# Attention: second copies on ScalarE, row tiles in another order, the triangle added by VectorE

## The edit

The mask matmul (an identity times the causal triangle, summed into the scores) goes; VectorE adds a float32 triangle to the diagonal block in PSUM ahead of the maxima. The row tiles of a head run in the order 7, 6, 0, 1, 5, 4, 2, 3, and buffers go by step. For tiles of more than four blocks ScalarE copies the second turned part, ahead of its next exponential; VectorE copies the first. Tile 4's five blocks of scores lie one block further in PSUM, so they are made 384 and 256 columns wide instead of 512 and 256. The loop is turned by one step, from 1 to 16; its work in each step keeps its order, and the projections keep their steps.

```diff
     V_CHUNKS = 4
-
-    parts = [[(lo, min(lo + 4, s % TB + 1)) for lo in range(0, s % TB + 1, 4)] for s in range(STEPS)]
+    ROW = (7, 6, 0, 1, 5, 4, 2, 3)
+
+    parts = [[(lo, min(lo + 4, ROW[s % TB] + 1)) for lo in range(0, ROW[s % TB] + 1, 4)] for s in range(STEPS)]
     upto = [sum(len(p) for p in parts[:s + 1]) for s in range(STEPS)]
     UNITS = upto[-1]
+    unit = [(s, n) for s in range(STEPS) for n in range(len(parts[s]))]
+    seconds = [sum(len(p) - 1 for p in parts[:s + 1]) for s in range(STEPS)]
+    SECONDS = seconds[-1]
...
+        def offset(i):
+            return P if i == CH // P else 0
...
             def scores(G, s, head, slot):
 
-                i = s % TB
+                i = ROW[s % TB]
                 t = G * STEPS + s
 
                 pe.wait_ge(y_lo, 2 * head + i // 4 + 1)
                 pe.wait_ge(probs_ready, t + 1)
                 b = sequence(G)
                 n = (i + 1) * P
-                for lo in range(0, n, CH):
-
-                    hi = min(lo + CH, n)
-                    wide = max(hi, lo + 2 * P)
+                o = offset(i)
+                for lo in range(0, o + n, CH):
+
+                    hi = min(lo + CH, o + n)
+                    first = max(lo, o)
+                    wide = max(hi, first + 2 * P)
                     for k, (one, two) in enumerate(PASSES):
-                        pe.matmul(ps_s[:, i % 2, lo:wide], y[:, slot, one, i * P:(i + 1) * P],
-                                  xk[:, b % 2, two, lo:wide], start=(k == 0), stop=(hi < n and k == 2))
-                pe.matmul(ps_s[:, i % 2, i * P:n], ident16[:, :], causal[:, :], start=False, stop=True)\
-                    .then_inc(scores_ready, 1)
+                        last = pe.matmul(ps_s[:, s % 2, first:wide], y[:, slot, one, i * P:(i + 1) * P],
+                                         xk[:, b % 2, two, first - o:wide - o], start=(k == 0), stop=(k == 2))
+                last.then_inc(scores_ready, 1)
...
 
-                    pe.wait_ge(pT_copied, UNITS * G + u + 1)
+                    was, part = unit[u - 2]
+                    round_ = G - (u < 2)
+                    if part == 0:
+                        pe.wait_ge(pT_first, STEPS * round_ + was + 1 + 2)
+                    else:
+                        pe.wait_ge(pT_second, SECONDS * round_ + seconds[was] + 2)
...
                 project_v(0, c)
-            for s in range(2):
+            for s in range(3):
                 scores(0, s, 0, 0)
+            turn(0, 0)
             with pe.Fori(0, B * PAIRS) as G:
-                for s in range(STEPS):
+                for s in range(1, STEPS + 1):
 
                     r = s + 2
                     scores(G + r // STEPS, r % STEPS, 2 * G + r // TB, (r // TB) % 2)
-                    turn(G, s)
-                    if s > 0:
-                        values(G, s - 1)
+                    turn(G + s // STEPS, s % STEPS)
+                    values(G, s - 1)
...
+            def take_turned(G, s):
+
+                act.wait_ge(turned, UNITS * G + upto[s])
+                if len(parts[s]) > 1:
+                    lo, hi = parts[s][1]
+                    u = upto[s] - 1
+                    act.wait_ge(pv_ready, G * STEPS + s + 1)
+                    act.activation(pT[:, s % 2, lo * P:hi * P], ps_t[:, u % 2, 0:(hi - lo) * P], ACT.Copy)\
+                        .then_inc(pT_second, 1)
+
+            take_turned(0, 0)
+            exponentials(0, 2)
             with act.Fori(0, B * PAIRS) as G:
-                for s in range(STEPS):
-
-                    act.wait_ge(turned, UNITS * G + upto[s])
+                for s in range(1, STEPS + 1):
+
+                    take_turned(G + s // STEPS, s % STEPS)
                     exponentials(G + (s + 2) // STEPS, (s + 2) % STEPS)
...
             def maxima(G, s):
 
-                dve.wait_ge(scores_ready, G * STEPS + s + 1)
-                dve.tensor_reduce(neg_max[:, s % 2:s % 2 + 1], ps_s[:, s % 2, 0:(s % TB + 1) * P], AX.X, ALU.max,
+                t = G * STEPS + s
+                i = ROW[s % TB]
+                o = offset(i)
+                diagonal = ps_s[:, s % 2, o + i * P:o + (i + 1) * P]
+                dve.wait_ge(scores_ready, t + 1)
+                dve.tensor_tensor(diagonal, diagonal, causal[:, :], ALU.add).then_inc(masked, 1)
+                dve.wait_ge(masked, t + 1)
+                dve.tensor_reduce(neg_max[:, s % 2:s % 2 + 1], ps_s[:, s % 2, o:o + (i + 1) * P], AX.X, ALU.max,
                                   negate=True).then_inc(max_ready, 1)
...
+            def take_turned(G, s):
+                t = G * STEPS + s
+
+                dve.wait_ge(probs_ready, t + 3)
+                dve.wait_ge(added, t + 1)
+                dve.reciprocal(inv_sum[:, s % 2:s % 2 + 1], row_sum[:, s % 4:s % 4 + 1]).then_inc(inv_ready, 1)
+                lo, hi = parts[s][0]
+                u = upto[s] - len(parts[s])
+
+                dve.wait_ge(turned, UNITS * G + u + 1)
+                dve.wait_ge(pv_ready, t + 1)
+                dve.tensor_copy(pT[:, s % 2, lo * P:hi * P], ps_t[:, u % 2, 0:(hi - lo) * P]).then_inc(pT_first, 1)
+
+            for s in range(3):
                 maxima(0, s)
+            take_turned(0, 0)
             with dve.Fori(0, B * PAIRS) as G:
-                for s in range(STEPS):
-                    t = G * STEPS + s
+                for s in range(1, STEPS + 1):
                     maxima(G + (s + 2) // STEPS, (s + 2) % STEPS)
-
-                    dve.wait_ge(probs_ready, t + 3)
-                    dve.wait_ge(added, t + 1)
-                    dve.reciprocal(inv_sum[:, s % 2:s % 2 + 1], row_sum[:, s % 4:s % 4 + 1]).then_inc(inv_ready, 1)
-                    for n, (lo, hi) in enumerate(parts[s]):
-                        u = upto[s] - len(parts[s]) + n
-
-                        dve.wait_ge(turned, UNITS * G + u + 1)
-                        dve.wait_ge(pv_ready, t + 1)
-                        dve.tensor_copy(pT[:, s % 2, lo * P:hi * P], ps_t[:, u % 2, 0:(hi - lo) * P])\
-                            .then_inc(pT_copied, 1)
-                    if s > 0:
-                        add(G, s - 1)
+                    take_turned(G + s // STEPS, s % STEPS)
+                    add(G, s - 1)
                     if s in projections and projections[s][0] == "y":
                         _, ahead, c = projections[s]
                         rest_of_y(c, 2 * G + ahead, ahead % 2)
-                add(G, STEPS - 1)
 
 
 class Shared:
```

More of the change, by code:

```diff
@@ L1875, in attention_phase @@
         inv_sum = s_.sb("inv_sum", [P, 2])
-        ident16 = s_.sb("ident16", [P, P], BF16)
-        causal = s_.sb("causal", [P, P], BF16)
+        causal = s_.sb("causal", [P, P])
         ps_s = s_.ps("ps_s", [P, 2, L])
@@ L1896, in attention_phase @@
         scores_ready = s_.sem("scores_ready")
+        masked = s_.sem("masked")
         max_ready = s_.sem("max_ready")
@@ L1899, in attention_phase @@
         turned = s_.sem("turned")
-        pT_copied = s_.sem("pT_copied")
+        pT_first = s_.sem("pT_first")
+        pT_second = s_.sem("pT_second")
         pv_ready = s_.sem("pv_ready")
@@ L1911, in _ @@
         def _(pool):
-            pool.memset(ident16[:, :], 0.0).then_inc(mask_steps, 1)
             pool.memset(causal[:, :], 0.0).then_inc(mask_steps, 1)
-            pool.wait_ge(mask_steps, 2)
-            pool.affine_select(out=ident16[:, :], in_=ident16[:, :], compare_op=ALU.not_equal, fill=1.0,
-                               base=0, pattern=[[-1, P]], channel_multiplier=1).then_inc(mask_steps, 1)
+            pool.wait_ge(mask_steps, 1)
             pool.affine_select(out=causal[:, :], in_=causal[:, :], compare_op=ALU.is_ge, fill=-1e30,
@@ L2008, in values @@
             def values(G, s):
-                i = s % TB
-                pe.wait_ge(pT_copied, UNITS * G + upto[s] + 2)
+                i = ROW[s % TB]
+                pe.wait_ge(pT_first, STEPS * G + s + 1 + 2)
+                if len(parts[s]) > 1:
+                    pe.wait_ge(pT_second, SECONDS * G + seconds[s] + 2)
                 pe.wait_ge(v_copied, V_CHUNKS * G + V_CHUNKS)
@@ L2036, in _ @@
             pe.wait_ge(x_staged, 1)
-            pe.wait_ge(mask_steps, 4)
             for c in range(2):
@@ L2070, in _ @@
                             project_v(G + 1, c)
-                values(G, STEPS - 1)
         @block.scalar
@@ L2088, in exponentials @@
                 t = G * STEPS + s
-                i = s % TB
+                i = ROW[s % TB]
                 act.wait_ge(max_ready, t + 1)
                 n = (i + 1) * P
-                act.activation(probs[:, s % 2, 0:n], ps_s[:, s % 2, 0:n], ACT.Exp, bias=neg_max[:, s % 2:s % 2 + 1],
+                o = offset(i)
+                act.activation(probs[:, s % 2, 0:n], ps_s[:, s % 2, o:o + n], ACT.Exp, bias=neg_max[:, s % 2:s % 2 + 1],
                                accum_out=row_sum[:, s % 4:s % 4 + 1]).then_inc(probs_ready, 1)
             act.sem_inc(probs_ready, 2)
```

(26 more changed lines are left out.)

## The program it belongs to

```python
def _L1_attn_ref(x, gamma, w_qkv, w_out):
    ...
    xn = x / jnp.maximum(l2, 1e-12) * scale_norm * gamma
    qkv = jnp.einsum('bnc,fc->bnf', xn, w_qkv)
    ...
    sim = jnp.einsum('bihd,bjhd->bhij', q, k)
    causal_mask = jnp.triu(jnp.ones((n, n), dtype=bool), k=1)
    sim = jnp.where(causal_mask, neg, sim)
    attn = jax.nn.softmax(sim, axis=-1)
    out = jnp.einsum('bhij,bjhd->bihd', attn, v)
    out = out.reshape(b, n, DIM_INNER)
    return jnp.einsum('bnf,cf->bnc', out, w_out)
...
x = x + _L1_attn_ref(x, gamma, w_qkv, w_out)
```

## Where the time went without the edit

| what | value |
|---|---|
| median of 3 runs (lowest, highest) | 2043.18 us (2040.76, 2043.46) |
| profiled execution: own time / span | 2043.49 us / 2041.7 us |
| whole span, busy: PE / DVE / ACT / POOL | 1727.6 / 1325.4 / 1030.0 / 836.5 us |
| one head in the loop (exponential of tile 7 to the next, 1399.08 to 1421.38) | 22.30 us |
| projection of y to the scores after it, PE starts 1414.93 to 1415.72 | 0.79 us |
| scores of tile 3 to the mask matmul, PE starts 1408.65 to 1409.44 | 0.79 us |
| mean of a maxima, 1 to 8 blocks | 291, 419, 558, 691, 815, 958, 1089, 1224 ns |
| mean of a turned copy, 1 to 4 blocks | 276, 410, 543, 680 ns |
| mean of an exponential, 4 and 5 blocks | 688, 796 ns |
| mean of a VectorE scale-and-add of 128x128 from PSUM (L2140) | 346 ns |

### Its profile

How to read it: one execution, slowest core, us unless ns; L and a number is a source line. 1 busy time by engine, 2 the same in 40 slices (tenths; PEclk the granted TensorE clock), 3 DMA queues, 4 the chain that set the end, 5 groups by cost and what they waited for, 6 DMA issues and landing times. The chain is left out here.

```text
span 2041.7 us, 39187 instructions
## 1 busy us (share of the span) xinstructions
PE 1727.6 (85%) x11178; PEld 1421.0 (70%) x11179; DVE 1325.4 (65%) x2911; ACT 1030.0 (50%) x2290; POOL 836.5 (41%) x909
## 2 busy tenths in 40 slices
PE   6789989989988729885399999999999999648883
PEld 3456656656655628774388899999899988648772
DVE  4588888888888563333567776776677677563334
ACT  4877686787674425552244333433344333235551
POOL 0577877877877237774100100010010000057772
PEclk8779789789785859998699999999999999659997
DMA  2344434434434131113000000000000000101115
GB/s 79 99 121 132 133 115 138 129 114 149 125 120 155 52 140 49 49 49 93 15 1 0 0 0 0 0 0 0 0 0 0 0 0 0 42 16 50 48 47 138
DMA packets 88913, 122.45 MB, mean 60 GB/s; under 512 B 12186, under 2 KB 45406, under 8 KB 88320
## 3 DMA queue, kind: packets, MB, share of 16 engines
q1 hardware_dynamic: 78752, 102.14, 16.5%
q0 software_dynamic: 9216, 17.85, 3.3%
q10 hardware_dynamic: 864, 1.51, 0.2%
HBM read 106.24 MB, written 16.25 MB: 60 GB/s over the span
## 5 line engine op out<-in xcount | busy, mean ns | idle before, releaser
L2093 ACT ACTIVATE attn_probs<-attn_ps_s,attn_neg_max 128x128 f32<-128x128 f32 (+7 forms) x258 | 190.6, 739 | 369.4 <-DVE attn_neg_max L2131 283.6
L535 POOL TENSOR_TENSOR taps_in<-mac_state,mac_c_all 128x512 f32<-128x512 f32 x256 | 325.7, 1275 | 80.7 <-DVE mac_state L999 64.6
L2016 PE MATMUL attn_ps_o<-attn_v,attn_pT 128*128 x2304 | 303.5, 277 | 2.2 <-issue 1.2
L2016 PEld LDWEIGHTS attn_ps_o<-attn_v,attn_pT 128*128 128x128 f32 x2304 | 277.6, 192 | 7.8 <-issue 5.7
L1990 PE MATMUL attn_ps_s<-attn_xk,attn_y 128*128 (+1 forms) x1158 | 268.0, 359 | 1.1 <-ACT attn_probs L2093 1.1
L2131 DVE TENSOR_REDUCE attn_neg_max<-attn_ps_s 128x1 f32<-128x128 f32 (+7 forms) x258 | 194.2, 753 | 75.1 <-PE attn_ps_s L1992 73.0
L1940 POOL CAST attn_m<-attn_m_all 128x256 fp32r (+1 forms) x33 | 13.2, 400 | 547.8 <-PE attn_ps_p L1960 545.5
L1761 ACT ACTIVATE experts_hT<-experts_ps_h,experts_b 128x128 f32<-128x128 f32 x576 | 164.2, 368 | 103.9 <-PE experts_ps_h L1728 103.9
L1990 PEld LDWEIGHTS attn_ps_s<-attn_xk,attn_y 128*128 128x128 f32 x1158 | 195.6, 191 | 26.3 <-issue 1.3
L2168 DVE COPY attn_pT<-attn_ps_t 128x512 f32<-128x512 f32 (+3 forms) x384 | 198.5, 545 | 2.6
L1224 PE MATMUL mac_bank<-ident,taps_in 128*128 128x128 f32 x1024 | 191.3, 326 | 8.5 <-POOL taps_in L535 8.3
(11 more groups left out here) (266 smaller groups left out, 3067.1 us busy)
## 6 DMA issues: line engine op xcount, KB each, us to landing
mac_c_all<-c_rows SPq DMA_DIRECT2D x256, 256.0 KB, 3.3
mac_b_all<-c_rows SPq DMA_DIRECT2D x40, 256.0 KB, 3.7
combine_rows<-expert_rows SPq DMA_DIRECT2D x32, 256.0 KB, 5.1
w<-in_w SPq DMA_DIRECT2D x2, 2048.0 KB, 10.2
experts_xs<-token_rows,source POOLq DMA_INDIRECT x144, 2.5
expert_rows<-experts_ys,target POOLq DMA_INDIRECT x144, 2.3
x<-in_hidden SPq DMA_DIRECT2D x8, 256.0 KB, 5.8
token_rows<-mac_stage SPq DMA_DIRECT2D x8, 256.0 KB, 3.9
```

The costliest lines, as they stand in the source:

```text
L535: pool.tensor_tensor(read[:, i % READS, :], state[:, i % STATES, :], c_all[:, i % CSLOTS, :], ALU.mult)\
L2016: last = pe.matmul(ps_o[:, 0:D], pT[:, s % 2, j * P:(j + 1) * P], v[:, G % 2, j, (s // TB) * D:(s // TB + 1) * D], start=(j == 0), stop=(j ...
L2093: act.activation(probs[:, s % 2, 0:n], ps_s[:, s % 2, 0:n], ACT.Exp, bias=neg_max[:, s % 2:s % 2 + 1], accum_out=row_sum[:, s % 4:s % 4 + ...
```

## Expected

TensorE was taken to bound attention: 22.30 us a head, less 0.72 of dropped work, plus 1.65 of waits, gives 23.2; 32 x 0.93 adds 30 us. Forecast 2073 us, range 2035 to 2090.

## On the chip

Change in run time: +0.94%.

The kernel with the change takes 2061.23 us (median of 4 runs, 2057.92 to 2063.02) against 2042.10 us before (now 4 runs, 2040.76 to 2043.46): ratio 1.0094, 95% interval 1.0082 to 1.0106. It is slower by 19 us. The profiled execution took 2063.02 us, its span is 2061.2 us.

The account below looks back on a forecast made before the run.

Parts of the forecast that it names:

- TensorE limits: Attention loop: TensorE is the limit, busy 99.71 of 100 us at full clock, against 71.51 for VectorE.
- A chain of 5.05 us on the other engines: Tile 4's scores to its turn: 5.05 us pass against 3.58 us of TensorE's work, so TensorE waits 1.5 us.
- The reordering makes the chain too long: Second projection of y, step 3: new tile order lengthens maxima-to-copy time from 3.43 to 4.15 us, though averages stay under TensorE's.
- Small waits of 0.15 us: Turns of tiles 7 and 6: TensorE waits 0.15 us, included in the 1.65 us added to a head.
- The dropped work, 0.72 us a head: TensorE in attention: mask matmuls 0.56 us and 128-column passes of tile 4's scores 0.16 us go, 23 us in all.
- The head of 22.30 us: Attention before the change: a head of 8 row tiles takes 22.30 us, 32 heads about 714 us.
- The sum: Whole kernel: a head goes from 22.30 to 23.2 us, 30 us more over 32 heads; slower was given 0.76.
- The way to the other side: At the turn of tile 4: VectorE gets ahead, no wait forms, 23 us gain remains, 2020 us; faster was given 0.18.
- Load: VectorE in attention: second copies free about 1.9 us a head, the triangle costs 2.8 us; average stays under TensorE's.

## Review

### Why the prediction was right, and where its sizes were off

**The main cause.** The changed kernel is slower because TensorE, the engine that sets the time in attention, stands still for 1.61 us once in each of the 32 heads (51 us), at the turn of tile 4, while the rest of a head has become 1.12 us shorter (36 us). The wait comes from the place of one VectorE item: the rest of y of a head's second projection (at step 3 of the pass, and at step 11 for the other head) stands ahead of tile 2's triangle and maxima, and of the copy of tile 5's first half, that empties the bank for the turn. With that item alone moved behind the next add, the same kernel took 2012.95 us, 0.9859 of the kernel before (0.9837 to 0.9880) instead of 1.0094, and TensorE was busy for 600.00 us of the 600 from 1100 to 1700 us, instead of 562.27.

**TensorE limits, so its dropped work counts and its waits count: right.** It was busy 99.71 of 100 us before, and the time of a head followed its work and its waits: a mean of 22.93 us with the wait of 1.61, and 21.45 us in the kernel with the item moved, which has 0.12 us of that wait left.

**A chain of 5.05 us on the other engines against 3.58 us of TensorE's work: right, and nearly to size.** This is the chain from tile 4's scores over its maxima and exponential, ScalarE's copy of y, the rest of y and tile 2's maxima to the copy of turned tile 5. From the start of the turn of tile 1, when tile 4's scores have been streamed (1403.52), to the start of the turn of tile 4 (1408.61) the changed kernel's trace has 5.09 us. TensorE's items in it take 3.48 us (1403.52 to 1406.21, and 0.79 for tile 3's scores). The wait is 1.61 us, where 1.5 was said. From the triangle of tile 4 to the copy of turned tile 5 it is 4.07 us (1403.72 to 1407.79), where 4.15 was said (the terms given for it add up to 4.13); the difference is in the two triangle steps, 0.33 and 0.32 us (1403.72 to 1404.05, 1406.92 to 1407.24), put at 0.36 each. From the copy's start to the turn it is 0.82 us (1407.79 to 1408.61), put at 0.7: the copy takes 0.67 us, and the turn starts 0.15 us behind its end.

**The reordering makes the chain too long: right for this wait, but not the whole story of the order.** With the order put back to 0 to 7 and all else left the kernel took 2040.23 us, 0.9987 of the one before (0.9977 to 0.9998). The wait of 1.61 us was gone, and one of 0.67 and 0.95 us in turn had formed behind the first projection of y of a head, where the values of tile 3 wait for the add of tile 2. An item of the same kind is the cause there: with the old order and every rest of y one step later the kernel took 2015.27 us. So with the triangle on VectorE a rest of y at the end of its own step makes TensorE wait in either order, 1.61 us a head in the new one and 0.81 in the old. Against each other the two orders are within 2.3 us when the rest of y is out of the way.

**Small waits of 0.15 us at the turns of tiles 7 and 6: wrong.** In the changed kernel's trace tile 7's turn follows tile 0's scores after 0.36 us and lasts 0.88 (1417.12, 1417.48, 1418.36), and tile 6's turn lasts 0.77 (1419.60 to 1420.37), as long as before (1400.54 to 1401.31). Nothing waits there: from 1100 to 1700 us the profile lists 26 waits of TensorE, one in each head, with a mean of 1.45 us and a longest of 1.5.

**The dropped work, 0.72 us a head: right, but it is not all that a head loses.** The mask matmuls are 8 x 0.07 = 0.56 us. The 128 columns of tile 4's scores were put at 0.16 us; with the order put back these scores take 0.89 us from start to start (1408.91 to 1409.80) against 1.05 before (1410.87 to 1411.92). But the head without its wait is 22.93 - 1.61 = 21.32 us, 1.12 less than the 22.44 of before. The missing 0.4 us is time in which the kernel before took longer over the same items, and which the prediction counted as work. Two parts of it can be seen. Tile 0's values took 0.35 us from their start to the projection (1409.73 to 1410.08) and take 0.15 now (1403.73 to 1403.88). And every second head, the one in which a new pass of the loop begins, was 0.3 us longer (22.6 against 22.3), 0.15 us on average. In the changed kernel all heads are alike; with the old order and the rest of y one step later they differ again (21.4 and 21.7 us). What made these small waits was not found; the trace names no engine.

**The head of 22.30 us: a short one taken for all.** It was read from one head; the mean was 22.44 us. From the mean the forecast of a head would have been 23.4 us instead of 23.2; 22.93 us were measured.

**The sum: right in direction, half as large again as measured.** 30 us were forecast and 19.1 us came by the medians. The wait was 0.11 us a head larger than said, 0.40 us more went away, and the small waits of 0.15 us were not there: 0.93 + 0.11 - 0.40 - 0.15 = 0.49 us a head, 16 us in all. The profiled executions differ by 19.5 us (spans of 2061.2 and 2041.7). Of the 3.8 us beyond the heads, 2.6 lie at the two ends of the attention (from its first scores to its last add 742.1 us against 723.8) and 1.2 outside it. The prediction had no term for them, and what makes them was not traced. That the loss came out at two thirds of the forecast and not at about half of it is due to these 3.8 us, and is luck.

**The way to the other side (2020 us: VectorE gets ahead, no wait forms): it exists, but not in this kernel.** VectorE doesn't get ahead by itself, as its queue reaches the rest of y first and holds everything behind it until ScalarE has copied y (0.79 us of idle time before 1406.31). The Trainium skill, PSUM — Partial Sum Buffer, section Engine vs sequencer instructions, says that ScalarE's and VectorE's queues are "strict FIFO"; the trace agrees, with the triangle of tile 2 starting at 1406.92 although its scores were over at 1405.19. Moving one item in that queue gave 2012.95 us.

**Load is not the cause.** VectorE is busy for 71% of the same stretch in the changed kernel (426.14 of 600 us) and 75% in the fast one (452.77 of 600 us) that has the same work. With the triangle back on TensorE, which takes eight additions of 0.294 us a head from VectorE (373.39 against 426.14 us busy in those 600), the kernel took 2053.84 us and still waited 0.79 us in each head. With the second copies back on VectorE, about 1.5 us a head more (465.00 against 426.14 us in those 600), it took 2063.89 us against 2061.23. The name in the profile, an exponential of ScalarE, misleads: it is the last event ahead of the turn, and with the rest of y moved the turn starts 0.01 us behind it instead of 0.10, but 0.145 to 0.147 us behind VectorE's copy in both, in about 30 heads of each.

### What to carry to other kernels

When VectorE or ScalarE serve a TensorE that is never idle, cost a change by chains and not by busy shares: take each pair of items that TensorE starts, add up what stands between them in the other engines' queues, and compare with TensorE's own work in that time. An item that waits for a third engine (here the rest of y, behind ScalarE's copy) belongs behind the items that free banks. Do this for every such place of the loop: the one that was computed here was the longest, and removing it by the order alone uncovered another. Measure more than one head for the starting point: here every second one was 0.3 us longer. Where a releaser is an event that the code doesn't wait for, read the program's waits, and see which candidate keeps its distance when an experiment shifts them. The Trainium skill, Perfetto Trace Analysis, section Optimization Strategy, says that a gap repeating on the engine that should be saturated can mean too little SBUF or PSUM for the next tile; here the repeated gap of 1.61 us was a turn waiting for one of two banks, and an earlier copy cured it without a third.

### What was not expected of the hardware

An in-place addition of a 128x128 float32 triangle in PSUM takes VectorE 294 ns on average, 0.32 to 0.33 us with the wait of the reduction behind it, against 0.07 us of TensorE for the same mask as a bf16 matmul. It is more than four times as long, and yet the kernels with it are 27 to 30 us faster than the one before once the waits are gone (rest of y one step later: 2012.95 and 2015.27 us against 2042.55 and 2042.02). The mask's share in this is 8 x 0.07 us in each of 32 heads, 18 us by estimate. No run has the rest of y one step later and the mask on TensorE, so that share is not measured by itself.
